# Gate and up products of a second feed-forward go round three PSUM banks

**Profiler page.** One profiled execution on the slowest core, in us unless ns is written; L12 is line 12 of the kernel. 1 busy time (PEld: TensorE's weight loads), 2 busy tenths in 40 slices (PEclk: granted clock), 3 DMA queues, 4 the chain that ended last, 5 costly groups with the idle time before them and its releaser, 6 DMA issues.

```text
span 1779.0 us, 22434 instructions
## 1 busy us (share of the span) xinstructions
PE 1356.1 (76%) x8120; PEld 695.2 (39%) x8120; DVE 1409.3 (79%) x2440; ACT 692.7 (39%) x2106; POOL 243.1 (14%) x197
## 2 busy tenths in 40 slices
PE   5043737889787988698878978798879887997775
PEld 4021314434363435343443435343534354343421
DVE  6988886877887787878887788779787888786786
ACT  2113205542374326442554236432734164414420
POOL 1102200031002200131003100320023001310000
PEclk9556867999899999999999989999999999999987
DMA  9165862043202410053104320342013300521002
GB/s 349 70 236 136 191 171 47 1 71 60 71 2 43 87 50 25 8 88 83 25 1 78 53 71 2 60 72 57 16 30 66 83 25 7 89 45 40 7 18 59
DMA packets 267428, 119.69 MB, mean 67 GB/s; under 512 B 244122, under 2 KB 244634, under 8 KB 265782
## 3 DMA queue, kind: packets, MB, share of 16 engines
q1 hardware_dynamic: 267318, 118.27, 28.5%
HBM read 49.04 MB, written 8.39 MB: 32 GB/s over the span
## 4 chain that ended last, share of the span: by engine, by line
DVE 45%; PE 33%; ACT 8%; issue 6%; DMA 4%; SPq 2%; POOL 0%; DVEq 0%; ACTq 0%
PE bank L1109 25%; PE bank L1196 6%; ACT region L545 4%; DVE amax L835 4%; DVE hid L840 3%; DVE pair L844 3%; DVE stats L696 2%; DMA hqt<-pair 2%; DVE region L935 2%; DVE th L877 2%; DVE pair L859 2%; DVE region L727 2%; DVE pair L852 2%; DVE sr L810 2%; SPq L302 1%
## 5 line engine op out<-in xcount | busy, mean ns | idle before, releaser
L1196 PE MATMUL bank<-w_dn,region 128*128 128x512 fp8e4 x1024 | 243.7, 386 | 41.6 <-DMA region<-region 41.6
L1109 PE MATMUL bank<-w_up,xt 128*128 128x512 fp8e4 x1024 | 247.6, 389 | 31.3 <-ACT region L503 16.6
L1109 PE MATMUL bank<-w_gate,xqt 128*128 128x512 bf16 x512 | 146.8, 414 | 99.4 <-DVE th L877 56.3
L430 POOL TENSOR_TENSOR region<-g,region 128x512 f16<-128x512 f32 x128 | 178.2, 1396 | 297.5 <-ACT region L503 289.8
L545 ACT ACTIVATE region<-bank,nm 128x77 f32<-128x77 f32 x512 | 161.0, 353 | 66.8 <-DVE nm L930 66.8
L512 ACT ACTIVATE th<-bank,each 128x512 f32<-128x512 f32 x112 | 77.0, 687 | 271.7 <-PE bank L1109 271.7
L877 DVE SCALAR_TENSOR_TENSOR th<-th,bank 128x512 f32<-128x512 f32 x112 | 76.8, 686 | 129.5 <-ACT th L512 129.5
L500 ACT ACTIVATE g<-bank 128x512 f32<-128x512 f32 x128 | 76.4, 597 | 246.9 <-PE bank L1109 188.4
L1196 PEld LDWEIGHTS bank<-w_dn,region 128*128 128x128 f16 x1024 | 101.5, 99 | 167.5 <-DMA region<-region 43.1
L1109 PE MATMUL bank<-w_down,hqt 128*128 128x512 bf16 x496 | 132.2, 427 | 43.8 <-DMA hqt<-pair 43.8
L1109 PEld LDWEIGHTS bank<-w_up,xt 128*128 128x128 f16 x1024 | 101.6, 100 | 162.2 <-ACT region L503 20.5
(11 more groups left out here) (208 smaller groups left out, 2468.5 us busy)
## 6 DMA issues: line engine op xcount, KB each, us to landing
xin<-in_x SPq DMA_DIRECT2D x16, 512.0 KB, 4.6
out_x<-x SPq DMA_DIRECT2D x16, 512.0 KB, 2.9
region<-in_w_up_t SPq DMA_DIRECT2D x1, 4096.0 KB, 13.7
hid<-in_gate_w SPq DMA_DIRECT2D x4, 1024.0 KB, 5.3
x<-in_gate_w SPq DMA_DIRECT2D x4, 1024.0 KB, 6.1
hid<-in_up_w SPq DMA_DIRECT2D x4, 1024.0 KB, 5.3
x<-in_up_w SPq DMA_DIRECT2D x4, 1024.0 KB, 5.7
hid<-in_down_w SPq DMA_DIRECT2D x4, 1024.0 KB, 4.8
```

Of the source, the lines that this page charges most:

```text
L430: eng.tensor_tensor(hn[1][:, t % 2, ns], g32[:, s % 2, :], hn[0][:, t % 2, ns], ALU.subtract).then_inc(sg["hl"], 1)
L1109: last = mm(out, lhs, rhs, start=(n == 0), stop=(n == len(pairs) - 1))
L1196: last = mm(bank[2 + t % 2][:, :], ht[i][:, t % 2, f, :], w_dn[:, f, :], start=(f == 0 and i == 0), stop=(f == KF - 1 and i == 1))
```

**Timings so far.**

| what | value |
|---|---|
| median of 3 runs | 1780.79 us (1778.44 to 1780.8) |
| the profiled execution's own time | 1780.83 us |
| its span in the profile | 1779.0 us |
| TensorE matmul busy | 1356.1 us (76%), 8120 instructions |
| VectorE busy | 1409.3 us (79%), 2440 instructions |
| ScalarE busy | 692.7 us (39%) |
| GpSimd busy | 243.1 us (14%) |
| the chain that ended last, by engine | DVE 45%, PE 33%, ACT 8%, issue 6%, DMA 4% |

**Task.**

```python
def nvfp4_linear(x, w, s_in):
    s_w = fp4_global_scale(w)
    xq = fake_quant_nvfp4(x, s_in)
    wq = fake_quant_nvfp4(w, s_w)
    return jnp.einsum('bsh,oh->bso', xq, wq)
gate_out = nvfp4_linear(x, gate_w, s_in[0])        # 512 -> 2048
up_out = nvfp4_linear(x, up_w, s_in[0])            # 512 -> 2048
hidden = jax.nn.silu(gate_out) * up_out
return nvfp4_linear(hidden, down_w, s_in_down[0])  # 2048 -> 512
...
x = x + jnp.tanh(g_ffn[1]) * _L1_ffn_ref(_layernorm(x, axis=-1), ...)
```

**Patch.** Product number `2u + i` (`i` is 0 for gate, 1 for up) goes to bank `4 + (2u + i) % 3`, and the readers follow. A gate product so refills the bank of the up product of two units before, and waits for its reader (`hid` of `u - 2`). An up product refills the bank of the gate product of one unit before, and waits for that one's last reader (`hg` of `u - 1`; `th` in the last group). Bank 6 is the attention's too, so unit 1 waits once for `p3l`. The order of the instructions on every engine stays as it was.

```diff
+        def gu_bank(u, i):
+            return 4 + (2 * u + i) % 3
...
-                eng.activation(th[:, u % 2, :], bank[4][:, :], ACT.Tanh, scale=half_cg[:, :]).then_inc(sg["th"], 1)
+                eng.activation(th[:, u % 2, :], bank[gu_bank(u, 0)][:, :], ACT.Tanh, scale=half_cg[:, :]).then_inc(sg["th"], 1)
...
-                eng.scalar_tensor_tensor(th[:, u % 2, :], th[:, u % 2, :], 1.0, bank[4][:, :], ALU.add,
+                eng.scalar_tensor_tensor(th[:, u % 2, :], th[:, u % 2, :], 1.0, bank[gu_bank(u, 0)][:, :], ALU.add,
                                          ALU.mult).then_inc(sg["hg"], 1)
...
-                eng.tensor_tensor(buf[:, n * D:(n + 1) * D], th[:, u % 2, :], bank[5][:, :], ALU.mult).then_inc(sg["hid"], 1)
+                eng.tensor_tensor(buf[:, n * D:(n + 1) * D], th[:, u % 2, :], bank[gu_bank(u, 1)][:, :], ALU.mult).then_inc(sg["hid"], 1)
...
             def gate_up(g, u):
                 t, n = divmod(u, 4)
                 ns = slice(n * D, (n + 1) * D)
-                for i, (w, read) in enumerate(((w_gate, "hg"), (w_gup, "hid"))):
-                    if u:
-                        want(pe, "th" if read == "hg" and g == GROUPS - 1 else read, g, u)
+                for i, w in enumerate((w_gate, w_gup)):
+                    if i == 0 and u >= 2:
+                        want(pe, "hid", g, u - 1)
+                    if i == 1 and u:
+                        want(pe, "th" if g == GROUPS - 1 else "hg", g, u)
                     if n == 0 and t % 2 == 0 and i == 0:
                         want(pe, "xqt", g, 16 * (t // 2 + 1))
                     if u == 0 and i == 0:
                         want(pe, "p3", g)
-                    last = product(bank[4 + i][:, :], [(xqt[:, t, k, :], w[:, k, ns]) for k in range(KD)])
+                    if u == 1 and i == 0:
+                        want(pe, "p3l", g)
+                    last = product(bank[gu_bank(u, i)][:, :], [(xqt[:, t, k, :], w[:, k, ns]) for k in range(KD)])
                     last.then_inc(sg["gate" if i == 0 else "gu"], 1)
```

More of the change, by code:

```diff
@@ L517, in silu4 @@
                     want(act, "hid", g, u - 1)
-                eng.activation(th[:, u % 2, :], bank[4][:, :], ACT.Silu, scale=cg[:, :]).then_inc(sg["th"], 1)
+                eng.activation(th[:, u % 2, :], bank[gu_bank(u, 0)][:, :], ACT.Silu, scale=cg[:, :]).then_inc(sg["th"], 1)
             def query(g, c):
```

**Estimate beforehand.** The prediction took TensorE and VectorE to hold each other up in turns in phase B. Of 24 us at most it took 16 us, plus 1 us in the last group: 1781 - 17 = 1764 us, between 1753 and 1777 us.

**Outcome.** Run time stayed within half a per cent, down by 0.28%.

| | before | after |
|---|---|---|
| median | 1779.43 us (1777.03 to 1780.8, 6 runs) | 1774.35 us (1772.57 to 1776.04, 6 runs) |
| span of the profiled execution | 1779.0 us | 1771.6 us |
| mean granted TensorE clock | 0.902 | 0.897 |

The ratio is 0.9972, with a 95% interval of 0.9959 to 0.9984: faster by 5.1 us (by the interval 2.8 to 7.3 us), where 17 us were forecast.

What follows compares the result with a forecast made beforehand.

Steps and rivals of the forecast that it cites:

- The wait and what ends it: In phase B TensorE's gate product waits for the previous unit's `hg`, 28 times; the change moves this wait to the up product.
- How much of it reaches VectorE's list: 28 waits in phase B, each 0.87 us shorter, give 24 us at most; about two thirds, 16 us, was taken.
- For the last group 1 us: In the last group up no longer waits for `hid`, but VectorE is nearly full: 1 us more gain.
- That it then reaches the end: Behind such waits TensorE sets the pace, so most of the 24 us should reach the kernel's end; 16 us taken.
- a discount only for transposes and ScalarE: Waits for transposes by DMA and for ScalarE don't move along and take up some gain, leaving about two thirds, 16 us.
- no wait becomes later than before: For the moved gate and up products: no wait gets later, no work is added, no order changes; no size given.
- an unlikely way to become slower: TensorE's clock comes down after the shifted idle times and the kernel ends at about 1790 us; chance of slower 0.05.
- such a meeting of GpSimd's and VectorE's work: Earlier products pull GpSimd's and VectorE's work into each other; kernel ends at about 1790 us; chance of slower 0.05.

**Why the prediction was too large.**

**The wait and what ends it: right.** The prediction said that TensorE stands at a gate product until VectorE's `hg` of the unit before, 28 times, and that with three banks the wait moves to the up product with gate already done. The trace shows 28 waits still, now at the up product; matmul idle time behind `hg` fell from 56.3 to 35.6 us, and at the wait examined the next product starts 0.87 us sooner after `hg`, exactly the time from the start of a gate product to that of the up product behind it. One reading was off: the waits are not one for each tile, but at units 1, 5, 13 and 14 of a group, and the fourth is 0.70 us of a weight load, with no matmul wait on the page.

**How much of it reaches VectorE's list: right in size.** It took two thirds of 28 x 0.87 us, 16 us. With the two lists of VectorE side by side, each middle group gains 2.0 us behind these waits, 7 x 2.0 = 14 us. The first two waits of a group yield 0.86 us each; of the second, 0.53 us are first lost, where an instruction of VectorE begins while GpSimd is in one and takes 0.69 us in place of 0.16 us, and won again at the next wait for tanh. The third yields 0.30 us, since VectorE has other work there, the fourth nothing. For the last group 1 us was forecast. The profiled execution gained 1.9 us there, but 1.3 us of it at the final down product, whose 16 matmuls took 5.22 us in place of 6.55 us with less of the low clock.

**That it then reaches the end: wrong, and this is the step that failed.** The prediction wrote that most should reach the end, with a discount only for transposes and ScalarE, and that "no wait becomes later than before". The main cause of the small gain is TensorE's clock: with the gate products moved, its low stretches fell elsewhere and were longer in all (0.897 of the full clock granted in place of 0.902), and in five groups the 12 matmuls of the attention's output projection for the third tile ran at 1.2 GHz (5.30 us) in place of 2.4 GHz (2.76 us). VectorE's wait for that projection grew from 29.4 to 42.9 us, 13.5 us, nearly the whole 14. In the middle groups the sum is +2.0 from the data waits, +0.64 at a down product that met less of the low clock, and -2.67 at the projection: nothing. The prediction did name the clock, but as an unlikely way to become slower and not as a term of the sum; a term of the same size as the gain belonged into it, and with it a wider range towards no change. The transposes and ScalarE, for which it did make a discount, took nothing in the middle groups.

**What the runs add.** With unused matmuls put in ahead of that projection it ran at the full clock again and VectorE's wait for it fell by 15.5 us, but the kernel by 2.9 us only, since other products took the low clock. With such matmuls in all long idle times of both kernels the change was worth 12.4 us, at nearly the same granted clock in both (0.924 and 0.923); but the changed kernel took 1774.5 us as without them, and the kernel before had become 7.4 us slower. With a statistic of 0.69 us added per group in both the change was worth 10.5 us (clock 0.897 and 0.899), with three of them 3.7 us (0.904 and 0.894). So the saving in the waits is steady, 16 to 21 us of TensorE's idle time in all five pairs, and between 4 and 12 us of it arrive: 4 to 5 us in the three pairs in which the changed kernel got less of the clock than the one before, over 10 us in the two in which it got as much to within 0.002. That no pair gave the full 14 us may be more than chance; whether it is stays open, as does why exactly the third tile's projection was hit: the waits ahead of it (0.32, 0.80, 0.86 and 0.4 us) are the same before and after.

The clock is not the only thing that moved. In the kernel before with matmuls in all long idle times, GpSimd's instructions started earlier and met one of VectorE's in each of seven groups, which took 1.53 us in place of 0.69 us: 5.8 us in all, 4.0 us net of two other such meetings that went away. How the slowdown (7.4 us by the medians, 3.7 us between the profiled executions) divides between this and the clock was not measured apart. The prediction had named such a meeting of GpSimd's and VectorE's work among the ways to become slower; between the two kernels that it compared, it cost nothing, as a wait for tanh of 2.85 us stood behind it.

**The rival that fell.** Four middle groups last 191.1 us in both kernels, which looked as if the clock held a group at a fixed length. With 0.69 us per group added to the changed kernel, 4.8 us in all, it took 7.9 us more, with 2.1 us per group, 14.7 us in all, 20.9 us more: delays add up, and more. Of the surplus, 2.4 and 4.9 us are VectorE's instructions that took longer beside GpSimd's.

**What to carry to other kernels.**

Where two engines wait for each other in turns, another bank lets the product be made inside the wait; its worth is at most one product's time for each wait, and rows of the timeline give it well (here 14 us of 16 forecast reached VectorE's list). Before it is booked as saved time, look at which long products of TensorE on the chain run at full clock: here five that fell to half the clock cost 13 us, nearly all of that. To judge such a change, compare it in two or three neighbouring programs (a small delay, some unused matmuls, in both kernels), look at the granted clock of both, and set VectorE's unchanged list side by side to tell the data waits from the clock, and from instructions of VectorE that became longer themselves.

**What the runs showed of the hardware that was not expected.**

A higher mean clock need not make a kernel faster. With unused matmuls in all long idle times the mean granted clock of the kernel before rose from 0.902 to 0.924, and the kernel became 7.4 us slower. Before, four gate and four up matmuls ran at 1.2 GHz (1.89 and 1.91 us) ahead of a wait of 2.27 us and cost nothing; with the added matmuls a gate product ran at 1.2 GHz (1.89 us) right behind a wait of 5.18 us and was on the chain. Added to this are the 4.0 us net by which VectorE's instructions beside GpSimd's became longer.

The Trainium skill (TensorE: Matmul & The Clock Gate, Terms) puts the penalty at the time spent below full clock times (1 - K/N), half of it here. By that rule the rise of the clock is an estimated saving of 0.098 x 1779.0 - 0.076 x 1782.8 = 39 us. The measurement is 7.4 us more, and it decides: the rule counts TensorE's own time, and here not all of it was on the chain.

The same page of the Trainium skill (TensorE: Matmul & The Clock Gate, Wait — 56ns, not 53.3ns?) gives 426.7 ns and 215.7 ns from start to start of matmuls of 512 columns at the two clocks. The trace agrees: from the first to the last of the 12 matmuls of the projection there were 4.66 us after and 2.39 us before, 0.424 us and 0.217 us each.

Some instructions of VectorE take longer when they begin while GpSimd is in an instruction. In the ten profiled executions, from 340 us on, one instruction of the input's quantisation (128x1024 values, bf16 in and f16 out as the profile has it) took 1.52 or 1.53 us all 27 times that it began so, and 0.68 to 0.70 us all 133 other times. So a change that moves only TensorE's products can make VectorE slower, by way of when GpSimd starts.

The waits just ahead of a product don't tell its clock: the same instructions of TensorE with waits equal to within 0.03 us were followed by the full clock in one program and by half of it in the other, five groups long.
